# Six scores and eight pairs of maxima move beside the last two expert fills of an attention and expert layer

**Profile.** How to read it: one execution, slowest core, us unless ns; L and a number is a source line. 1 busy time by engine, 2 the same in 40 slices (tenths; PEclk the granted TensorE clock), 3 DMA queues, 4 the chain that set the end, 5 groups by cost and what they waited for, 6 DMA issues and landing times.

```text
span 923.7 us, 16083 instructions; the slowest of 8 cores (908.2 to 923.7 us)
## 1 busy us (share of the span) xinstructions
PE 873.7 (95%) x6108; PEld 490.4 (53%) x6108; DVE 742.5 (80%) x1317; ACT 681.5 (74%) x1323; POOL 168.6 (18%) x145
## 2 busy tenths in 40 slices
PE   3799599999999999999999999999999999999997
PEld 3798589999998333333334333333333333333343
DVE  4765579999998179999999989998999998986842
ACT  4763244554444678898899898889889989989984
POOL 1140158878866100000000000002000000000020
PEclk9888678888888589999999999999999999999999
DMA  7577988111000004314043040430412101001011
GB/s 197 145 190 204 138 127 121 35 35 37 13 2 2 1 1 55 41 16 55 1 55 49 9 55 1 55 50 7 55 27 29 12 2 12 4 10 13 1 12 46
DMA packets 28190, 44.35 MB, mean 48 GB/s; under 512 B 7044, under 2 KB 19524, under 8 KB 27332
## 3 DMA queue, kind: packets, MB, share of 16 engines
q1 hardware_dynamic: 24032, 39.38, 25.3%
q10 hardware_dynamic: 4080, 3.93, 1.8%
HBM read 27.60 MB, written 11.57 MB: 42 GB/s over the span
## 4 chain that ended last, share of the span: by engine, by line
PE 77%; DVE 12%; DMA 5%; issue 2%; SPq 1%; POOL 1%; ACT 1%; DVEq 0%; ACTq 0%; POOLq 0%
PE sc L620 25%; PE st L607 22%; DVE mx L1073 11%; PE sc L598 10%; PE st L585 8%; PE st L582 5%; PE token_banks L531 3%; PE token_banks L525 3%; DMA raw<-in_L_ffn_Wg 2%; DMA q_parts_d<-part 1%; DMA bo<-in_L_attn_bo 1%; PE token_banks L517 1%; POOL hid L851 1%; PE sc L647 1%; ACT pr L829 0%
## 5 line engine op out<-in xcount | busy, mean ns | idle before, releaser
L1073 DVE TENSOR_REDUCE mx<-sc 128x1 f32<-128x512 f32 x1024 | 645.9, 684 | 107.3 <-PE sc L598 104.1
L829 ACT ACTIVATE pr<-st 128x512 f32<-128x512 f32 x1024 | 528.1, 608 | 70.2 <-PE st L607 64.2
L598 PE MATMUL sc<-kr,qr 48*128 48x512 f32 x1024 | 352.6, 447 | 19.8 <-DMA qr<-q_parts_d 9.1
L607 PE MATMUL st<-qr,kr 50*128 50x512 f32 x1024 | 314.9, 426 | 2.3 <-ACT pr L829 1.3
L607 PEld LDWEIGHTS st<-qr,kr 50*128 50x128 f32 x1024 | 173.4, 188 | 247.4 <-ACT pr L829 212.3
L620 PE MATMUL sc<-pr,v_all 128*17 128x512 f32 x2048 | 274.3, 608 | 0.0
L598 PEld LDWEIGHTS sc<-kr,qr 48*128 48x128 f32 x1024 | 170.8, 193 | 59.6 <-DVE mx L1073 45.9
L585 PE MATMUL st<-xo,experts 64*128 64x512 f32 x768 | 166.6, 438 | 2.1 <-ACT uc L780 1.4
L585 PEld LDWEIGHTS st<-xo,experts 64*128 64x128 f32 x768 | 126.6, 219 | 8.7 <-issue 2.8
L864 POOL TENSOR_TENSOR den<-den,raw 128x1024 f32<-128x1024 f32 (+1 forms) x2 | 4.8, 2388 | 578.0 <-DMA raw<-oT 578.0
L582 PE MATMUL st<-experts,hid 64*128 64x256 f32 x768 | 104.1, 304 | 0.5 <-POOL hid L851 0.5
(11 more groups left out here) (115 smaller groups left out, 353.4 us busy)
## 6 DMA issues: line engine op xcount, KB each, us to landing
kr<-k_parts_d SPq DMA_DIRECT2D x48, 256.0 KB, 6.5
k_parts_d<-part SPq DMA_DIRECT2D x16, 512.0 KB, 4.3
x_in<-in_x SPq DMA_DIRECT2D x8, 512.0 KB, 6.9
qr<-q_parts_d SPq DMA_DIRECT2D x48, 64.0 KB, 7.3
q_parts_d<-part SPq DMA_DIRECT2D x4, 512.0 KB, 5.2
raw<-oT SPq DMA_DIRECT2D x60, 32.0 KB, 2.5
raw<-in_L_ffn_Wg ACTq DMA_DIRECT2D x5, 256.0 KB, 3.9
raw<-in_L_ffn_Wu ACTq DMA_DIRECT2D x5, 256.0 KB, 2.8
```

The lines of the kernel that those rows point to most:

```text
L598: nc.tensor.matmul(c.sc[:, at * GT:(at + 1) * GT], c.qr[slot][r0:r0 + TERMS, t * P:(t + 1) * P], c.kr[slot][r0:r0 + TERMS, b * GT:(b + 1) ...
L607: nc.tensor.matmul(c.st[z % STB][:, :], c.kr[slot][r0:r0 + ROWS, k0:k0 + P], c.qr[slot][r0:r0 + ROWS, j * GT:(j + 1) * GT], start=True, st ...
L829: nc.scalar.activation(c.pr[:, z % PROBS, :], c.st[z % STB][:, :], ACT.Exp).then_inc(s.st_read, 1)
L1073: nc.vector.reduce_max(c.mx[:, to % SLOTS, t, b:b + 1], c.sc[:, at * GT:(at + 1) * GT], AX.X).then_inc(s.sc_read, 1)
```

**Timings so far.**

| what | value |
|---|---|
| time, median of 3 runs | 922.23 us (922.18 to 922.88) |
| profiled execution, its own time | 925.5 us |
| its span, slowest core (core 2) | 923.7 us |
| spans of all cores | 908.2 to 923.7 us |
| busy on core 2: TensorE, VectorE, ScalarE | 873.7, 742.5, 681.5 us |
| granted clock, mean: core 0, core 2 | 0.947, 0.924 |

**Reference program.**

```python
xn = layernorm(x)
q, k, v = xn @ W.T + b                         # 16 heads of 16
probs = softmax(q * SCALE @ k.T)               # 4096 keys for each query
attn = (probs @ v) @ Wo.T + bo
gate, up = xn @ Wg[e], xn @ Wu[e]              # e = 0..7, inner width 256
experts = sum_e weight[token, e] * ((silu(gate) * up) @ Wd[e])
out = x + attn + experts
```

**Change tried.** The scores of tiles 0 to 5 are issued among the steps of the last fills, and the banks `st` are shared by fills and scores in one order of turns (scores 0 to 3 take turns ahead of the last two fills). The lower halves of the last two fills start nine steps later. The first six exponentials follow ScalarE's evacuations of fills 92, 93 and 94, two each; the experts' buffers are laid out in another order so that the `pr` tiles that they write are free by then. Two more tiles of eight maxima for each half of the rows, 32 maxima, are taken ahead of the main loop: 288 in place of 256. Of their pairs, eight in place of four are kept for the last fills, at chosen steps; the other 136 (before: 124) are spread over the steps from 36 on. In the main loop the first head takes maxima at each of its tiles 6 to 15, where the first one before was at tile 19.

```diff
-EARLY_TILES=16
-GAP_PAIRS = 4
+EARLY_TILES = 18
 RESERVE = 18
+START = 16
+EARLY_SCORES = 4
...
+GAP = PAIRS * LAST_DOWN
+GAP_PAIRS = [GAP + n for n in (1, 3, 5, 7, 11, 15, 19, 23)]
+FIRST_SCORES = {GAP: 0, GAP + 2: 1, GAP + 6: 2, GAP + PAIRS + LAG: 3, GAP + 24: 4, GAP + 26: 5}
...
-            take = (i + 1) * rate // (ROUNDS * SPR) > i * rate // (ROUNDS * SPR)
-            near = [m for m in left[grp][:RESERVE + 1] if m[0] < h + SLOTS - (i < RESERVE)]
+            take = (i + 1) * rate // (ROUNDS * SPR) > i * rate // (ROUNDS * SPR) or h == 0 and i < START
+            take = take and (h > 0 or i >= len(FIRST_SCORES))
+            near = [m for m in left[grp][:RESERVE + 1] if m[0] < h + SLOTS - (h > 0 and i < RESERVE)]
...
-        begin = PAIRS * f
+        begin = PAIRS * f + (PAIRS + LAG if f >= LAST_DOWN else 0)
...
-        at = FIRST_STEP + x * (gap - FIRST_STEP) // (pairs - held) if x < pairs - held else gap
+        n = x - (pairs - len(GAP_PAIRS))
+        at = FIRST_STEP + x * (GAP - FIRST_STEP) // (pairs - len(GAP_PAIRS)) if n < 0 else GAP_PAIRS[n]
...
+    c.hg[0], c.uc[0] = sb("hg0", [P, GT], F32), sb("uc0", [P, GT], F32)
     c.hid = [[sb(f"hid{i}{hl}", [P, KC, GT], F32R) for hl in range(2)] for i in range(2)]
-    c.hg, c.uc = ([sb(f"{n}{i}", [P, GT], F32) for i in range(2)] for n in ("hg", "uc"))
+    c.hg[1], c.uc[1] = sb("hg1", [P, GT], F32), sb("uc1", [P, GT], F32)
...
+def st_place(f=None, z=None):
+    if z is None:
+        return f + (EARLY_SCORES if f >= LAST_DOWN else 0)
+    return z + (LAST_DOWN if z < EARLY_SCORES else len(FILLS))
+
+ST_TURNS = {st_place(f=f): ("fill", f) for f in range(len(FILLS))}
+ST_TURNS.update({st_place(z=z): ("score", z) for z in range(ALL * SPR)})
+
+def wait_st(pe, s, turn):
+    if turn >= STB:
+        kind, n = ST_TURNS[turn - STB]
+        pe.wait_ge(s.ex_read if kind == "fill" else s.st_read, n + 1)
...
     for step in range(len(FIRST_MAXIMA)):
+        if step in FIRST_SCORES:
+            if FIRST_SCORES[step] == 0:
+                pe.wait_ge(s.ones_in, SLOTS * DMA)
+            score(0, FIRST_SCORES[step])
         for y in FIRST_MAXIMA[step]:
             max_bank(y)
...
-    pe.wait_ge(s.ex_read, len(FILLS))
-    pe.wait_ge(s.v_ones, 1)
-    pe.wait_ge(s.pv_zero, 1)
-    pe.wait_ge(s.ones_in, SLOTS * DMA)
...
     for f in range(len(FILLS)):
         evacuate(f)
+        if f == LAST_DOWN - 2:
+            act.wait_ge(s.half_hid, KC * STEPS - 1)
+            exponentials(0)
+            exponentials(1)
+        if f == LAST_DOWN - 1:
+            exponentials(2)
+            exponentials(3)
+        if f == LAST_DOWN:
+            exponentials(4)
+            exponentials(5)
...
-    act.wait_ge(s.added, 2 * STEPS)
-    for z in range(ALL * SPR):
+    for z in range(len(FIRST_SCORES), ALL * SPR):
```

More of the change, by code:

```diff
@@ L179, in first_maxima @@
     steps, pairs = max(UPPER_HALF) + 1, FIRST_COUNT // 2
-    gap = PAIRS * LAST_DOWN
-    held = min(GAP_PAIRS, pairs)
     per = [[] for _ in range(steps)]
     for x in range(pairs):
-        at = FIRST_STEP + x * (gap - FIRST_STEP) // (pairs - held) if x < pairs - held else gap
+        n = x - (pairs - len(GAP_PAIRS))
+        at = FIRST_STEP + x * (GAP - FIRST_STEP) // (pairs - len(GAP_PAIRS)) if n < 0 else GAP_PAIRS[n]
         per[at] += [2 * x, 2 * x + 1]
@@ L237, in expert_tensors @@
     sb, _, _ = tools(nc, ctx)
+    c.hg, c.uc = [None, None], [None, None]
+    c.hg[0], c.uc[0] = sb("hg0", [P, GT], F32), sb("uc0", [P, GT], F32)
     c.hid = [[sb(f"hid{i}{hl}", [P, KC, GT], F32R) for hl in range(2)] for i in range(2)]
-    c.hg, c.uc = ([sb(f"{n}{i}", [P, GT], F32) for i in range(2)] for n in ("hg", "uc"))
+    c.hg[1], c.uc[1] = sb("hg1", [P, GT], F32), sb("uc1", [P, GT], F32)
     c.dn = [sb(f"dn{i}", [P, 2, D], F32) for i in range(2)]
@@ L568, in expert_half @@
         k, p, q = WTERMS[n]
-        out, entry = c.st[f % STB], m % ENTRIES
+        turn = st_place(f=f)
+        out, entry = c.st[turn % STB], m % ENTRIES
         opens, closes = n == 0 and grp == 0, n == PAIRS - 1 and grp == 1
@@ L572, in expert_half @@
             pe.wait_ge(s.e_low, m + 1)
-            if f >= STB:
-                pe.wait_ge(s.ex_read, f - STB + 1)
+            wait_st(pe, s, turn)
             if kind == "down":
@@ L603, in score @@
         slot, r0 = rows_slot(h)
-        if z >= STB:
-            pe.wait_ge(s.st_read, z - STB + 1)
+        turn = st_place(z=z)
+        wait_st(pe, s, turn)
+        if i == 0 and n % ROUNDS == 0:
+            m = CHAINS.index(h)
+            pe.wait_ge(s.max_rows_in[m % 2], (m // 2 + 1) * MOVES * DMA)
         k0, j = (n % ROUNDS * 4 + i // 2) * P, i % 2
-        nc.tensor.matmul(c.st[z % STB][:, :], c.kr[slot][r0:r0 + ROWS, k0:k0 + P], c.qr[slot][r0:r0 + ROWS, j * GT:(j + 1) * GT],
+        nc.tensor.matmul(c.st[turn % STB][:, :], c.kr[slot][r0:r0 + ROWS, k0:k0 + P], c.qr[slot][r0:r0 + ROWS, j * GT:(j + 1) * GT],
                          start=True, stop=True).then_inc(s.st_full, 1)
@@ L612, in times_v @@
         h, r = divmod(n, ROUNDS)
+        if n == 0 and half == 0:
+            pe.wait_ge(s.v_ones, 1)
+            pe.wait_ge(s.pv_zero, 1)
         if r == 0 and half == 0 and h:
@@ L661, in tensor_program @@
     for z in range(ALL * SPR):
[L662 to L665, removed]
+        if z >= len(FIRST_SCORES):
+            score(*divmod(z, SPR))
         if MAIN_MAXIMA[z] is not None:
@@ L770, in evacuate @@
         kind, i, half, m = expert_of(f)
-        out, u = c.st[f % STB][:, :], KC * i + half
+        out, u = c.st[st_place(f=f) % STB][:, :], KC * i + half
         act.wait_ge(s.ex_full, f + 1)
@@ L803, in hidden_high, with exponentials @@
         nc.scalar.activation(c.hid[i % 2][0][:, half, :], c.uc[half][:, :], ACT.Identity).then_inc(s.hid_high, 1)
+    def exponentials(z):
+        act.wait_ge(s.st_full, z + 1)
+        nc.scalar.activation(c.pr[:, z % PROBS, :], c.st[st_place(z=z) % STB][:, :], ACT.Exp).then_inc(s.st_read, 1)
     for f in range(len(FILLS)):
         evacuate(f)
+        if f == LAST_DOWN - 2:
[8 more added lines that the diff above has]
+            exponentials(5)
         for m in range(EARLY, 3 * E):
@@ L816, in keep_sums @@
         act.wait_ge(s.pv_done, (h + 1) * ROUNDS * 2)
+        if h == 0:
+            act.wait_ge(s.added, 2 * STEPS)
         if h >= 2:
@@ L827, in scalar_program @@
             act.wait_ge(s.pv_done, (z - PROBS) // 4 + 1)
-        act.wait_ge(s.st_full, z + 1)
-        nc.scalar.activation(c.pr[:, z % PROBS, :], c.st[z % STB][:, :], ACT.Exp).then_inc(s.st_read, 1)
+        exponentials(z)
     keep_sums(LAST)
```

**Predicted.** VectorE's maxima were taken to pace the experts (with TensorE on core 2), idle engines and a low clock the stretch after the last fills. +7 - 5 - 5 - 3 = -6 us, perhaps 2 more, gave 915 us, between 907 and 923.

**Effect.** Faster: a run takes 1.1% less time than it did.

The changed kernel takes 911.99 us (910.33 to 913.68, 4 runs), the one before 922.56 us (922.18 to 923.34, 4 runs): ratio 0.9889, 95% interval 0.9867 to 0.9912, so about 10.5 us faster. Ratios and their intervals here compare the fast runs of two kernels, while the times given are medians of all runs. The profiled execution took 913.68 us, with spans from 892.0 to 911.9 us; core 2 is the slowest again.

What follows compares the result with a forecast made beforehand.

Steps and rivals of the forecast that it cites:

- the cost in the experts: Experts: 24 more reductions, 14.9 us of VectorE, partly hidden on core 2, lengthen them there by 6 to 7 us.
- The two of -5 us: After last fills: table load and six exponentials inside a wait, 5 us; maxima keeping TensorE busier, 5 of 8 us.
- the last: Later: 32 maxima fewer, at about 0.07 us each, save 2 to 3 us in all.
- the strongest on the other side: Experts bound by VectorE on every core, 15 us more, clock falling afterwards as before: 929 us; slower given 0.16.
- perhaps 2 us more: After the fills VectorE no longer lies idle, perhaps 2 us more gained beyond the sum.

**Why the prediction was right, and where its steps were wrong.**

The forecast was 915 us, faster, by a sum of +7 - 5 - 5 - 3 us and a little more; the kernel takes 912.0 us in place of 922.6 us. The direction and the range held, but of the four terms only the first, the cost in the experts, was right. The two of -5 us didn't come, the last was five times too small, and that these errors nearly cancelled was luck.

**Main cause.** The gain comes from the main loop of attention, because 32 of VectorE's maxima were moved out of it. From the exponential of tile 48 to the last one it takes 554.4 us, before 569.7 us, within 0.3 us on every core; the experts, which took the maxima over, grew by 6.3 us on the slowest core. With nothing changed but 18 early tiles of maxima in place of 16, that stretch measured 554.4 us as well; with only the first head's order changed 563.9 us.

The unit of that loop is a group of four score tiles: four scores and three, four or no maxima on TensorE, a reduction on VectorE for each maximum, four exponentials on ScalarE, one product with the values. What the move took away are groups with four maxima: 85 before, 58 after.

**What a maximum costs in the loop: the step that was mis-sized.** The prediction priced it at 0.07 us, from two stretches of 200 us with 306 and 253 VectorE operations and nearly the same pace, and got 3 us in all. (Of these operations 288 and 225 are maxima; with those counts the price is 0.07 us again.) The second stretch has 63 maxima fewer, but only 12 fewer of the groups with four (35 in the first, 23 in the second), and those are what costs; the 32 maxima that the change moved took 27 such groups away. Head by head the trace of before has 39.2 us for 57 maxima and 36.2 us for 52; that of after 38.0 for 55 and 35.2 for 50: 0.5 to 0.6 us for each. But the later heads with 42, 38 and no maxima take 37.4, 35.2 and 35.9 us and flatten a mean that holds them. The head with 42 maxima has six groups with four, a head with 57 has nine: 3 x 0.6 us is the whole difference of 1.8 us between them.

Group by group, from exponential to exponential on core 2 before, a group lasts 2.11 us in the median without maxima, 2.11 us with three and 2.72 us with four. The timeline of the kernel before shows both kinds, ScalarE first, then VectorE:

```profile
397.04 8.39 ACT L829 ACTIVATE pr<-st 128x512 f32<-128x512 f32 x16 [0.46 <-PE st L607]
406.08 6.28 ACT L829 ACTIVATE pr<-st 128x512 f32<-128x512 f32 x12 [0.65 <-PE st L607]
```

```profile
401.24 1.89 DVE L1073 TENSOR_REDUCE mx<-sc 128x1 f32<-128x512 f32 x3 [0.22 <-PE sc L598]
403.33 2.48 DVE L1073 TENSOR_REDUCE mx<-sc 128x1 f32<-128x512 f32 x4 [0.21 <-PE sc L598]
```

In groups with none or three ScalarE does its exponentials back to back: 16 in 8.39 us are 2.10 us for four, the length of such a group. There VectorE's three reductions, 1.89 us, fit in. Four reductions take 2.48 us and don't: TensorE waits for VectorE to free a bank (86 waits, 43.3 us in all, from tile 48 on; after 58 waits, 30.2 us), and ScalarE then waits 0.65 us for its score (80 waits, 52.9 us, most of them 0.65 us; after 61 waits, 38.7 us). So three maxima in a group cost no time and a fourth 0.61 us. Of these 0.61 us, 0.37 are VectorE's own excess over ScalarE (2.48 - 2.11); the rest, 0.24 us, is a pause of VectorE (0.21 to 0.47 us between groups in the rows above and just behind them), and what makes it wasn't found. It isn't the place of the fourth maximum in TensorE's order: issued after the product with the values, it left that stretch at 570.8 us. By the counts, 27 groups with four fewer x 0.61 = 16.5 us, against 15.3 measured. A shorter reduction, which would show VectorE's part most directly, wasn't tried.

The Trainium skill ("VectorE: DVE Perf Modes", the section on the perf-mode tier table) has `tensor_reduce` at the 1x rate whatever its source and type. All reductions of maxima here have one form, float32 from a PSUM bank, so no run here shows that rule for other sources or types; back to back one took 0.60 to 0.62 us in the experts and in the loop alike, and the mean record is 684 ns in both kernels.

**What the maxima cost in the experts: the step held.** The forecast was 6 to 7 us on the slowest core, as VectorE had an idle share there; measured 6.3 us (182.3 to 188.6), with the granted clock at 0.81 both times. It depends on that clock. At 0.81 TensorE shares the pace and VectorE has slack: 12 more pairs cost about 5 us in the mean of such cores. At 1.0 (2.4 GHz) VectorE is busy 49.8 of 50 us already, and 12 pairs cost 10 us, 16 pairs 15.0 us. On a chip that granted 1.0 to all cores there, the 18 early tiles alone gained nothing in the total, ratio 0.9989 (0.9964 to 1.0014): 15 us lost in the experts and 15 us won in the loop. This is the outcome that the prediction named as the strongest on the other side, for its first half.

The Trainium skill ("TensorE: Matmul & The Clock Gate", Part 1) tells of a limiter that takes a whole die to 13/16 of the clock once three of its cores run dense matmuls. The level is that of the traces, 0.81. Their extent differs, and the measurement decides: in the run after, cores 4 and 5 were granted 1.0 for 0.92 of the experts while cores 6 and 7 of the same die had 0.81, and on one of the chips all eight had 1.0.

**The gap after the last fills: two terms of -5 us that failed.** One was that the table load and six exponentials, done in the wait for the last hidden tile, take 5 us off; the other that the fuller gap shortens the time at the low clock. From the last gate or up product to exponential 48 the slowest core took 50.1 us before and 49.7 after, the mean of the cores 46.5 and 46.1, and the time at 1.2 GHz was 30.7 us on the slowest core both times. The first exponential did start 5 us earlier. But eight pairs of maxima at VectorE's pace and six scores stand among the last down fills, whose last product started 17.8 us after the last gate or up product, not 11.0; ScalarE waited 7.26 us for it, and exponential 6 came no earlier (18.9 us after that gate or up product, before 17.0). The price of that added work was left out of the sum. Without the early scores and with four pairs beside the last fills, not eight, the rest of the change alone gave a ratio of 0.9916 (0.9889 to 0.9942) to the kernel before, beside 0.9893 (0.9836 to 0.9950) for the whole change on the same chip: no difference that can be told from nothing.

**The first head's order: at most the "perhaps 2 us more" of the prediction.** The first head's maxima from tile 6 on, alone, gave a ratio of 0.9909 (0.9881 to 0.9937), nearly the gain of the whole change, with nothing added to the experts: 5.8 us in the loop, by eleven groups of four maxima fewer, and 4.0 us up to exponential 48, where the time at 1.2 GHz was 13.2 us, against 23.9 us in a kernel with the old order on the same chip. In the changed kernel most of the second part is not seen (46.1 and 44.7 us in two profiles, with the early scores; 43.4 us without; 46.5 us before).

**What stays open.** The loop's gain of the two parts isn't their sum (15.3 and 5.8 alone, 15.3 together); that fits the counts of groups with four maxima, 58, 74 and 58, against 85 before. The whole change wasn't run on the chip where all cores had 1.0 in the experts, nor its two parts on the chip of the first comparison. How long the low clock lasts varied among the cores of one kernel, 6.8 to 30.7 us in the run after, and what sets it was not isolated. It weighs as much as the whole gain: in that run the stretch up to exponential 48 took 40.8 us on the core with 6.8 us of low clock and 49.7 us on one with 30.7 us. The start to the first maximum, 2.2 us shorter on core 2, differs as much among the cores of one run and isn't laid to the change.

**What to carry to other kernels.**

Price a moved operation by the smallest repeating unit of its loop, group by group, not by the mean of a long stretch: an engine that shows 90% busy there may be free in most groups and hold up the others, and only work taken from those others is worth anything. Work moved ahead of a loop is paid at the limit of where it goes, and that limit can depend on the granted clock: here 12 pairs of maxima cost 5 us at 0.81 and 10 us at 1.0. When idle time is filled, put the filling work into the sum as well.

**What the hardware showed that I had not expected.**

- The granted clock in a dense stretch differed between chips and between cores of a die: 0.81 on some, 1.0 on others. The kernel before took 922.6, 906.3 and 918.0 us in the three sets of runs.
- After the last fills TensorE stayed at 1.2 GHz for 6.8 to 30.7 us although it showed busy nearly all the time. On core 2 after, the low level began near 300.4 and ended near 331.1, while the row of 300 to 340 has TensorE busy 38.73 of 40 us.
- In the main loop ScalarE's waits for a score go with groups with four maxima: 80 waits before, with 85 such groups, and 61 after, with 58. Groups with three and groups without any both last 2.11 us.
